# Second attention of a two-layer transformer kernel: first batch prepared in the stage before, stacks copied directly, product with the values in two halves

**Profile.** The page is one execution under the profiler, slowest core; times in us unless marked ns, Lnnn a source line. Parts: engine busy times, 40 slices in busy tenths (PEclk is TensorE's granted clock), DMA queues, the critical chain, the costliest instruction groups (busy, mean ns, idle before and its releaser), DMA issues. The chain is left out here.

```text
span 968.8 us, 15182 instructions
## 1 busy us (share of the span) xinstructions
PE 772.5 (80%) x4988; PEld 360.4 (37%) x4988; DVE 739.5 (76%) x1382; ACT 670.8 (69%) x1417; POOL 186.4 (19%) x207
## 2 busy tenths in 40 slices
PE   5889889899887677323639999999863899979996
PEld 2433334333333232122301222221263576747764
DVE  3999999999999573687656888997066577657776
ACT  2899998998997345230314888888432899869985
POOL 0000000000000000000251322710000465536644
PEclk8699899999999899555655999999585899989999
DMA  6232232232340501700030010100000000000000
GB/s 210 76 120 66 87 110 65 91 106 66 98 133 1 141 0 46 236 4 1 9 127 17 23 55 31 48 1 1 1 1 0 2 2 2 13 15 2 2 13 13
DMA packets 38421, 49.33 MB, mean 51 GB/s; under 512 B 4961, under 2 KB 30049, under 8 KB 38305
## 3 DMA queue, kind: packets, MB, share of 16 engines
q1 hardware_dynamic: 38192, 48.16, 15.9%
q10 hardware_dynamic: 144, 0.13, 0.1%
HBM read 31.43 MB, written 17.83 MB: 51 GB/s over the span
## 5 line engine op out<-in xcount | busy, mean ns | idle before, releaser
L786 DVE TENSOR_REDUCE neg_max<-PS 128x2 f32<-128x1024 f32 x128 | 149.9, 1220 | 31.8 <-PE PS L647 31.2
L738 ACT ACTIVATE exp_ring<-PS 128x512 f32<-128x512 f32 x256 | 133.8, 605 | 48.4 <-PE PS L677 48.2
L380 DVE TENSOR_REDUCE neg_max<-PS 128x2 f32<-128x1024 f32 x128 | 155.8, 1218 | 10.1 <-PE PS L238 9.4
L1674 POOL CAST o<-o 128x512 f16<-128x512 f32 x144 | 120.6, 837 | 204.8 <-ACT o L1665 202.9
L1734 DVE TENSOR_TENSOR o<-o 128x512 f16<-128x512 f32 x144 | 101.7, 715 | 56.3 <-POOL o L1674 34.9
L1626 PE MATMUL PS<-w_high,o 128*128 128x128 f16 x576 | 104.0, 219 | 7.3 <-DVE o L1734 7.3
L247 PE MATMUL PS<-ident,exp_ring 128*128 128x128 f32 x512 | 86.9, 295 | 24.3 <-ACT turned L322 23.7
L1628 PE MATMUL PS<-w_low,o 128*128 128x128 f16 x576 | 103.8, 219 | 0.0
L1629 PE MATMUL PS<-w_high,o 128*128 128x128 f16 x576 | 103.8, 219 | 0.0
L312 ACT ACTIVATE exp_ring<-PS,neg_max 128x512 f32<-128x512 f32 x128 | 90.4, 706 | 13.8 <-DVE neg_max L380 12.4
L247 PEld LDWEIGHTS PS<-ident,exp_ring 128*128 128x128 f32 x512 | 58.5, 147 | 110.2 <-issue 76.1
(11 more groups left out here) (271 smaller groups left out, 1351.5 us busy)
## 6 DMA issues: line engine op xcount, KB each, us to landing
q_scratch<-qk_parts SPq DMA_DIRECT2D x60, 128.0 KB, 1.7
k_scratch<-qk_parts SPq DMA_DIRECT2D x60, 128.0 KB, 1.8
q_stack<-q_scratch SPq DMA_DIRECT2D x17, 384.0 KB, 3.7
k_stack<-k_scratch SPq DMA_DIRECT2D x17, 384.0 KB, 4.5
qk_parts<-in_piwT SPq DMA_DIRECT2D x1, 2048.0 KB, 9.2
w_stage<-in_fcT SPq DMA_DIRECT2D x8, 256.0 KB, 4.5
w_stage<-in_prT SPq DMA_DIRECT2D x8, 256.0 KB, 6.1
q_stack<-q_scratch SPq DMA_DIRECT2D x3, 512.0 KB, 3.8
```

What stands on the lines that cost most here:

```text
L380: nc.vector.tensor_reduce(M.nm0[:, n % 4, :], PS[:, bank:bank + 2, :], AX.X, ALU.max, negate=True)\
L738: nc.scalar.activation(M.Pr[:, n % RING, :], PS[:, 4 + n % 3, :], ACT.Exp, scale=A.scale).then_inc(exp_done, 1)
L786: nc.vector.tensor_reduce(cols, PS[:, bank:bank + 2, :], AX.X, ALU.max, negate=True).then_inc(freed, 1)
L1674: nc.gpsimd.tensor_copy(M.hh[n % Q][:], M.sq[n % Q][:]).then_inc(hi_done, 1)
```

**Timings so far.**

| what | before |
|---|---|
| time, median of 3 (lowest, highest) | 970.77 us (967.14, 973.17) |
| the profiled execution's own time | 970.59 us |
| span of its profile | 968.8 us |
| busy over the span: PE, DVE, ACT, POOL | 80%, 76%, 69%, 19% |
| maxima of the second attention (L786, DVE), 128 x 1220 ns | 149.9 us |
| exponentials (L738, ACT), 256 x 605 ns | 133.8 us |
| idle ahead of the exponentials, released by L677 | 48.4 us |

**Computes.**

```python
x = _layernorm(x + _L0_ffn_ref(x, ...))
x = _layernorm(x + _L1_attn_ref(x, ...))

def _L1_attn_ref(X, W_in, b_in, W_out, b_out, gamma, beta):
    # X: 4 batches x 512 tokens x 128; 16 heads of 8
    xn = (X - mu) * jax.lax.rsqrt(var + EPS) * gamma + beta
    q, k, v = jnp.split(xn @ W_in + b_in, 3, axis=-1)
    q, k, v = (to_heads(q), to_heads(k), to_heads(v))
    q, k = (_rope(q), _rope(k))
    scores = jnp.einsum('bhqd,bhkd->bhqk', q, k) / jnp.sqrt(jnp.float32(DH))
    attn = jax.nn.softmax(scores, axis=-1)
    ctx = jnp.einsum('bhqk,bhkd->bhqd', attn, v)
    ctx = ctx.transpose(0, 2, 1, 3).reshape(b, s, d)
    return ctx @ W_out + b_out + X
```

**Patch.** The last part of the feed-forward stage now also projects, rotates and splits queries and keys of batch 0, and issues their copies straight from the split parts into the stacks (24 copies, six of them for the first group); the normalisation there moves from VectorE to ScalarE. The other batches' stacks are copied directly too, six copies to a batch, without DRAM scratch. The projections of batch 1 and the values of batch 0 stand before and between the first eight maxima, in PSUM banks 4 to 7. Fourteen pairs of maxima instead of sixteen stand ahead of the first step; the transpose of a group's maxima moves from behind the product of its step to ahead of the maxima of the step after. The product with the values is issued in two halves of 256 queries, the second one behind the first scores of the next step. The row of the maxima and the band of ones move inside the stack (row 31 instead of 24), and the second scores read 32 rows instead of 25, the first 31 instead of 24. The memsets of the value tiles move to GpSimd.

```diff
 class Plan1:
+    LEAD = 14
...
-        for nb in range(2):
-            self.order += [("proj", nb, i) for i in range(5)]
-        self.order += self.maxima(0) + [("turn", 0)] + self.maxima(1)
+        pairs = [use for g in range(self.G) for use in self.maxima(g)]
+        self.order = pairs[:8] + [("turn", 0)] + pairs[8:self.LEAD]
         for k in range(self.K):
             self.step.append(len(self.order))
-            g, s = k // 4, k % 4
-            if g + 2 < self.G:
-                self.order += [("sm", g + 2, s, pair) for pair in range(2)]
-            if s == 0 and g + 1 < self.G:
-                self.order.append(("turn", g + 1))
-            nb, i = g // 4 + 2, k % 16 - 1
+            if k % 4 == 1 and k // 4 + 1 < self.G:
+                self.order.append(("turn", k // 4 + 1))
+            self.order += pairs[self.LEAD + 2 * k:self.LEAD + 2 * k + 2]
+            nb, i = k // 16 + 2, k % 16 - 1
             if nb < self.NB and 0 <= i < 5:
                 self.order.append(("proj", nb, i))
+        self.early = [("proj", 0, 4)] + [("proj", 1, i) for i in range(5)]
...
 def attention1(nc, M):    # sync
-            def load(nb):
-                sp.wait_ge(bounced[nb], 16 * 6)
+            def load(nb, split, stack, parts):
+                sp.wait_ge(split, nb)
                 if nb >= 2:
                     sp.wait_ge(st_ready, 16 * J * (nb - 1))
-                for dst, src in ((M.Q1, M.q1_dram), (M.K1, M.k1_dram)):
-                    sp.dma_start(dst[nb % 2][:, :, :], src[nb].rearrange("j r w t -> (j r) w t")).then_inc(stack_in[nb], 16)
+                for r, i in enumerate(parts):
+                    sp.dma_start(stack[nb % 2][r::4, :, :], M.qk[:, nb % 2, i, 0, :])\
+                      .then_inc(M.stack_in[nb], 16)
...
                            # tensor
+            def product(k, half):
...
+                cols = slice(half * S // 2, (half + 1) * S // 2)
                 for j in range(J):
                     h = w * J + j
-                    mm = pe.matmul(PS[32 * j:32 * j + 32, 7, :], M.V1[b % 2][:, kt, 32 * h:32 * h + 32],
-                                   M.Pr[:, (J * k + j) % RING, :], start=(kt == 0), stop=(kt == 3), skip_group_check=True)
-                mm.then_inc(pv_done, 1)
+                    mm = pe.matmul(PS[32 * j:32 * j + 32, 7, cols], M.V1[b % 2][:, kt, 32 * h:32 * h + 32],
+                                   M.Pr[:, (J * k + j) % RING, cols], start=(kt == 0 and half == 0),
+                                   stop=(kt == 3 and half == 1), skip_group_check=True)
+                if half == 1:
+                    mm.then_inc(pv_done, 1)
...
+            early(0)
+            early(1)
+            pe.wait_ge(M.first_in, 16 * 6)
+            pairs = [use for use in A.order[:A.step[0]] if use[0] == "sm"]
+            for n in range(8):
+                score_max(pairs[n])
+                if 1 <= n <= 4:
+                    early(n + 1)
             turn_max(("turn", 0))
+            pe.wait_ge(M.stack_in[0], 16 * 18)
+            pe.wait_ge(proj_out, len(A.early))
+            for n in range(8, A.LEAD):
+                if n >= 11:
+                    score_t(0, n - 10)
+                score_max(pairs[n])
+                if n == 10:
+                    score_t(0, 0)
             for k in range(K):
                 uses = A.slots(k)
                 if k + 1 < K:
                     score_t(k + 1, 0)
                     score_t(k + 1, 1)
+                if k:
+                    product(k - 1, 1)
...
+                for use in uses:
+                    if use[0] == "turn":
+                        turn_max(use)
                 for use in uses:
                     if use[0] == "sm":
                         score_max(use)
                 if k + 1 < K:
                     score_t(k + 1, 2)
                     score_t(k + 1, 3)
-                product(k)
+                product(k, 0)
...
+            product(K - 1, 1)
...
                            # scalar
-                    if k % 4 == 0 and k and j == 0:
+                    if k % 4 == 0 and k and j == 1:
                         take_output(k // 4 - 1)
...
 def ffn(nc, M):           # sync
             sp.wait_ge(l1_in, 16 * M.n_l1)
+            sides = ((M.Q1[0], (0, 0, 1)), (M.K1[0], (2, 3, 2)))
+            for n, (dst, parts) in enumerate(sides):
+                sp.wait_ge(split, n + 1)
+                for r, i in enumerate(parts):
+                    sp.dma_start(dst[r::4, 0, :], M.qk[0::4, 0, i, 0, :]).then_inc(M.first_in, 16)
+            for w in range(1, 4):
+                for dst, parts in sides:
+                    for r, i in enumerate(parts):
+                        sp.dma_start(dst[r::4, w, :], M.qk[w::4, 0, i, 0, :]).then_inc(M.stack_in[0], 16)
...
                            # tensor
+            turn_x(0)
+            pe.wait_ge(l1_in, 16 * M.n_l1)
+            pe.wait_ge(xnT_c, 1)
+            for bank, w_, i in ((3, M.Win, 0), (6, M.WinR, 0), (7, M.Win, 1), (0, M.WinR, 1)):
+                if bank in (7, 0):
+                    pe.wait_ge(var, i + (bank == 0))
+                pe.matmul(PS[:, bank, :], w_[:, i * D:(i + 1) * D], M.xT[:, 0:S], start=True, stop=True).then_inc(turning, 1)
+            for b in range(1, B):
+                turn_x(b)
...
                            # scalar
             root(0)
+            norm(0)
             root(1)
-            for b in range(B):
+            take(0)
+            norm(1)
+            root(2)
+            norm(2)
+            high_turned(0, M.turn_q[0])
+            root(3)
+            norm(3)
...
                            # vector
             add(0)
+            factors(0)
             add(1)
-            for b in range(B):
-                norm(b)
-                if b + 2 < B:
-                    add(b + 2)
+            factors(1)
+            add(2)
+            factors(2)
+            dve.wait_ge(l1_in, 16 * M.n_l1)
+            rotate(0, 0, 3, M.turn_q)
+            add(3)
+            join(0, rotate(0, 1, 6, M.turn_q), M.turn_q)
+            rotate(1, 0, 7, M.turn_k)
+            low_turned(0, M.turn_q)
+            join(1, rotate(1, 1, 0, M.turn_k), M.turn_k)
+            factors(3)
+            low_turned(1, M.turn_k)
```

More of the change, by code:

```diff
@@ L522, in attention1 @@
         k_own = sem("k_own")
[L523 to L528, removed]
         max_in = [sem(f"max_in{i}") for i in range(2)]
+        v_set = sem("v_set")
         doubled = sem("doubled")
@@ L568, in _ @@
-            bounce(1)
-            load(1)
-            max_row(0)
-            for b in range(B):
[L572 to L577, removed]
-                if b + 2 < B:
-                    load(b + 2)
+                sp.dma_start(M.Q1[g // W % 2][31:128:32, g % W, :], M.mrow[g % 2][0:4 * J, :]).then_inc(max_in[g % 2], 16)
@@ L581, in _ @@
+            load(1, q_split, M.Q1, (0, 0, 1))
+            max_row(0)
+            load(1, k_split, M.K1, (2, 3, 2))
+            for g in range(G - 1):
+                max_row(g + 1)
+                nb = g // W + 1
+                if g % W == 0 and 2 <= nb < B:
+                    load(nb, q_split, M.Q1, (0, 0, 1))
+                    load(nb, k_split, M.K1, (2, 3, 2))
         @block.gpsimd
@@ L600, in take_v @@
             def take_v(nb):
[L601 to L604, removed]
+                pool.wait_ge(proj_out, 5 * nb + 1)
+                if nb == 1:
+                    pool.wait_ge(v_set, 2)
+                elif nb >= 2:
                     pool.wait_ge(pv_done, 16 * (nb - 1))
@@ L646, in score_max @@
                     j = 2 * pair + i
-                    mm = pe.matmul(PS[:, bank + i, :], rows(M.Q1, g, j, 24)[:, qt * P:(qt + 1) * P], rows(M.K1, g, j, 24),
+                    mm = pe.matmul(PS[:, bank + i, :], rows(M.Q1, g, j, 31)[:, qt * P:(qt + 1) * P], rows(M.K1, g, j, 31),
                                    start=True, stop=True)
@@ L676, in score_t @@
                     pe.wait_ge(max_in[g % 2], 16 * (g // 2 + 1))
-                pe.matmul(PS[:, 4 + n % 3, :], rows(M.K1, g, j, 25)[:, kt * P:(kt + 1) * P], rows(M.Q1, g, j, 25),
+                pe.matmul(PS[:, 4 + n % 3, :], rows(M.K1, g, j, 32)[:, kt * P:(kt + 1) * P], rows(M.Q1, g, j, 32),
                           start=True, stop=True).then_inc(st_ready, 1)
-            def product(k):
+            def product(k, half):
                 g, kt = k // 4, k % 4
                 b, w = g // W, g % W
[L683 to L689, removed]
+                if half == 0:
+                    if kt == 0:
+                        if w == 0:
+                            pe.wait_ge(v_in, b + 1)
+                        if g:
+                            pe.wait_ge(o_evac, g)
+                    pe.wait_ge(exp_done, J * (k + 1))
+                cols = slice(half * S // 2, (half + 1) * S // 2)
@@ L712, in _ @@
                     score_t(k + 1, 1)
-                g = k // 4 + 2
-                if k % 16 == 8 and g < G:
```

(128 more changed lines are left out.)

108 lines of the change are left out of this document (41 added, 67 removed).

**Predicted.** The prediction took VectorE's row maxima to bound the steady steps, and 25.3 us of preparation to delay the first score. Its terms, 8 - 3.5 + 4 + 1.5 - 2.5 = 7.5 us, rounded up, gave 962 us, range 953 to 971.

**After the run.** The kernel now needs 0.88% less time.

| | before | after |
|---|---|---|
| time, median (lowest to highest) | 969.59 us (967.14 to 973.17), 7 runs | 961.36 us (960.36 to 964.52), 7 runs |
| ratio after / before, 95% interval | | 0.9912 (0.9892 to 0.9932) |
| profiled execution: span | 968.8 us | 959.7 us |
| ScalarE's idle time ahead of the exponentials | 48.4 us | 33.3 us |
| VectorE's idle time ahead of the maxima (L786) | 31.8 us | 38.2 us |

The account below looks back on a forecast made before the run.

Parts of the forecast that it names:

- The end: Last eight of the 64 steps: the prediction had no term for them and expected no gain there.
- The start: Ahead of the first score: 18 further copies at 0.43 us each, first score near 486 us, 8 us gained.
- The projections between the first maxima: First maxima: four projections of batch 1, 2.04 us each at the low clock, stand between them; some 3.5 us lost.
- The clock in the first steps and the earlier exponentials: First steps: high clock for batch 2's projections, about 4 us gained; two maxima fewer ahead, exponentials 1 to 2 us earlier.
- The steady groups: Steady steps: halves change nothing; maxima wait for the reduction, 0.2 us in each of 15 groups, 2.5 us lost.
- The way to a slower kernel: All 64 steps: halves' fixed cost and the turn's bubble add 0.3 us each, 19 us, about 982 us; slower: chance 0.08.
- The sum: Whole kernel: 8 - 3.5 + 4 + 1.5 - 2.5 = 7.5 us gained, rounded up for 25 us that could shrink further.

**Why the prediction was right in its sum and wrong in its terms.**

The prediction, 962 us, met the measured 961.36 us, but by luck: its terms were off by up to 9.6 us and the errors cancelled. By the two traces the changed kernel won 7.7 us from the end of the feed-forward part (the matmul that spreads its result over the rows) to the output of the first group of heads, lost 8.1 us in the steady groups behind it, and won 9.6 us in the last eight of the 64 steps. The first two all but cancel, so that the measured gain is about what the end won, and the prediction's sum had nothing for the end.

**The main cause of that gain: in the last steps, which have no maxima left, TensorE's granted clock no longer falls from 2.4 to 1.2 GHz, and its work is in a denser order.** From the output copy of group 13 to that of group 15 the time fell from 25.48 to 15.84 us. The two halves of the product are enough for it: with nothing but the halves put into the kernel before, this stretch took 15.60 us and the kernel 961.29 us against 970.73 us. But the halves are not what makes the whole change faster: the changed kernel with the product put back in one piece took 961.46 us, just as long. It lost almost nothing in the steady groups (139.03 us, against 138.35 before and 146.47 with the halves), and its last two groups took 19.94 us, since the clock fell some 12 us into them and not after 3 us as before; why so late stays open, scatter between executions included. The halves win at the end what they lose in the steady groups; with the halves in the last eight steps alone the changed kernel took 955.71 us.

- **The end (predicted: nothing).** The prediction looked at the steady steps, in which VectorE is the bound, and gave the halves no worth. In the last steps of the kernel before, the product in one piece and the wait for the exponentials take turns: TensorE waits about half a microsecond in a step, its granted clock falls from 2.4 to 1.2 GHz and a step takes 3.69 us. With the halves a step takes 1.96 us at the high clock. Four score matmuls that nobody reads, added to each of these steps of the kernel before, made it faster (963.53 against 967.38 us); in its trace the clock fell 13 us behind the output of group 13 and not 3 us. The Trainium skill, page "TensorE: Matmul & The Clock Gate", section "Part 1: The HAM clock gate", says that the throttled state is the default and that activity releases the throttle; the run with the added matmuls agrees with it. About 8 of the 9.6 us are the clock and the rest the denser order, by an estimate from the run with the product back in one piece, where a last step took 2.38 us at the high clock.
- **The start (predicted: the first score 8 us earlier; measured 3.6 us).** That the stage ends only after SyncE has issued all copies was right; what failed was the size of one issue, 0.43 us taken from the loads of the kernel before, where these copies started 0.64 us apart: the last 18 took 11.4 us and not 7.7. A nearer price stood in the trace before, 1.75 us for three copies out of the same split parts. SyncE ended at 487.1 us and the attention began at 487.8, not at 483 us. With these 18 of the 24 copies issued behind that point instead, the first score came 11.5 us earlier still, and the kernel took 949.84 us.
- **The projections between the first maxima (predicted: 3.5 us lost; measured: 0.2).** From first score to the first transpose of maxima it took 9.84 us before (494.25 to 504.09) and 10.02 us after (491.44 to 501.46). After two projections at the low clock the clock was high, and those between the maxima took 1.12 us, not 2.04.
- **The clock in the first steps and the earlier exponentials (predicted: 4 and 1.5 us).** The stretch from first score to first output shrank by 4.1 us in the two traces. The first projection inside the steps still took 2.08 us, the next one 1.12. But this stretch took 39.69 us in the trace before and 37.66 us in that of the kernel with the unread matmuls, which is the same program up to there: in the first the clock rose 34.4 us behind the first score, in the second 28.7 us, and in the changed kernel 27.7 us. So about half of the 4.1 us may be scatter, and the parts of this term stay open.
- **The steady groups (predicted: 2.5 us lost; measured 8.1 us).** A group rose from 9.93 to 10.70 us. Two steps failed. The prediction gave TensorE slack, but in the steady stretch that it read this from TensorE is busy for 19.23 of 20 us, against 19.27 for VectorE. And it held that the product costs the same either way: the halves take 0.57 us each at the high clock (645.07 to 645.64), 1.14 together, where one piece took 1.00 us, and VectorE then waits for scores that stand behind a half (0.26 us). The halves alone, put into the kernel before, make a group 10.23 us; all other changes without the halves 10.04 us; both together 10.70 us, so that 0.36 of the 0.77 us come only when both are there. The wait of the maxima's transpose for the reduction just ahead of it was the prediction's one loss here, 0.2 us in a group (and 15 times 0.2 is 3.0 us, not 2.5). With the maxima two pairs further ahead that wait was gone and a group took 10.38 us, 0.32 less; the 10.04 us suggest that it costs so much only beside the halves, but how the two act on each other was not taken apart.
- **The way to a slower kernel.** The price named, 0.3 us for each of 64 steps, was too high but of the right kind: 0.77 us a group is 0.19 us a step. The end and the start paid for it.
- **The sum.** The terms add up to 7.5 us. The forecast of 962 us takes 8.8, the rest being put down to a start that could shrink further; that part had no row behind it.

**What to carry to other kernels.**

Look at the stretch in which the bounding engine has run out of work as a stage of its own: here the last eight of 64 steps won about as much as the whole change. Where TensorE and ScalarE take turns there, try large matmuls cut so that they fit between the small ones, and leave them whole where another engine is the bound: that gave 955.71 us here, against 961.36 us with the cut everywhere. And run the change without each of its parts before giving a part the credit: here the whole change was as fast without the halves. DMA issues that nobody waits for yet do not belong at the end of a stage whose successor starts only when the issuing engine is through; and take the price of an issue from copies of the same kind.

**What the runs showed of the hardware that was not expected.**

- TensorE's clock fell without a long pause: in the trace before, TensorE had been at work for 4.94 of 6 us (670 to 676 us), with waits of 0.54 and 0.42 us for an exponential, and from 675.60 us on the low clock shows. When it falls varies: with the product in one piece in the changed kernel the high clock lasted until about 681 us, with a wait of 0.53 us in each step, some 12 us behind the output copy of group 13 where it was 3 us before.
- A copy of 32 partitions of 1 KB each within the chip (out of the split parts into the stacks) kept SyncE for 0.64 us, from one start to the next (475.65 to 477.56 us for three); loads of a whole stack from DRAM started 0.48 us apart (492.14 and 492.62 us), each taking 0.43 us.
- Extra TensorE work shortened the kernel by 3.9 us (963.53 against 967.38 us, ratio 0.9927).
